# Layer norm tail on two engines, first block of y kept in SBUF across a stage seam, and three PSUM banks for the transposes of y

### What does this kernel compute?

```python
# 16 batch rows of x: 512 tokens x 512 features
def layer0(x, ctx, mask):                      # cross attention, 16 heads, 77 keys
    ...
    resid = x + context @ Wo + bo
    mu = mean(resid); var = mean((resid - mu) ** 2)
    return (resid - mu) * rsqrt(var + 1e-5) * gamma + beta        # "y"

def mamba(y):
    h = y * rsqrt(mean(y * y) + 1e-5) * norm_w                    # "rinv" is this rsqrt
    zxbcdt = h @ in_proj_w                                        # z | x | B | C | dt
    dt = softplus(dt + dt_bias); xBC = silu(conv4(x | B | C))
    ...                                                           # selective scan over 512 tokens, 16 heads of 64, state 128
    u = rms(scan_out * silu(z)) * gnorm_w
    return y + u @ out_proj_w

def layer1(h, enc): ...                        # layer norm and a second cross attention
out = layer1(mamba(layer0(x, ctx, mask)), ctx)
```

### What does the change do?

- Layer 0, the last seven blocks: gamma and beta of blocks 57, 59, 61 and 63 are done by DVE, the others by POOL as before. ACT sums the squares of the last eight blocks behind the next `normalise` of its slot, not ahead of it. The projections of blocks 59, 61 and 63 write the QUERY bank.
- The seam: y and rinv of the first row and the four copies of the identity (`eyes`) are loaded by layer 0's SyncE program, once the last query has been projected, into buffers that mamba keeps. Mamba scales y ahead of splitting the first part of the weights. High and low parts of the z weights are made later: by ACT behind `tap_cb(b, 1)`, by DVE behind the convolution of B.
- Mamba, each row: the turns of y write banks X, Y, ZX, X, not 0, 1, 0, 1. DVE splits blocks 0 and 1 ahead of the first scan, 2 and 3 ahead of the second. `outputs` of tile 6, which writes bank Y, waits for the split of block 1.
- Buffers are laid out in another order in mamba and layer 1.

```diff
+        DRAIN = SLOTS - 8
+        def by_vector(i):
+            return i > DRAIN and (i - DRAIN) % 2 == 1
+        def shifted_at(i):
+            if by_vector(i):
+                return late_shifted, (i - DRAIN) // 2
+            return shifted, sum(not by_vector(j) for j in range(i))
+        def out_bank(i):
+            return QUERY if i > SLOTS - PROJECT and i % 2 else OUT
...
             def project(i):
-                w.wait_ge(summed, i - 1)
+                w.wait_ge(summed, i - 1 if out_bank(i - 1) == out_bank(i) else i - 2)
+                if out_bank(i) == QUERY:
+                    w.wait_ge(q_ready, SLOTS - 1)
...
-                if 0 <= t - SQUARE < SLOTS:
+                if 0 <= t - SQUARE < DRAIN:
                     square(t - SQUARE)
...
                 if 0 <= t - NORM < SLOTS:
                     normalise(t - NORM)
+                if DRAIN <= t - SQUARE < SLOTS:
+                    square(t - SQUARE)
...
# vector, end of layer 0
+                if 0 <= t - NORM < SLOTS and by_vector(t - NORM):
+                    i = t - NORM
+                    w.wait_ge(normed, i)
+                    e.tensor_tensor(y[:, i % YR, :], y[:, i % YR, :], gamma[:], ALU.mult).then_inc(late_scaled.sem, 1)
+                    w.wait_ge(late_scaled, (i - DRAIN) // 2)
+                    e.tensor_tensor(y[:, i % YR, :], y[:, i % YR, :], beta[:], ALU.add).then_inc(late_shifted.sem, 1)
# gpsimd
-                if 0 <= t - NORM < SLOTS:
+                if 0 <= t - NORM < SLOTS and not by_vector(t - NORM):
# sync, layer 0
                 if t == SLOTS:
                     w.wait_ge(q_summed, last(rows - 1))
+                    w.wait_ge(rinv_stored, 0)
+                    e.dma_start(first_y[1][:], scratch["rinv"][0]).then_inc(first_loaded.sem, 16)
+                    for q in range(TQ):
+                        w.wait_ge(y_stored[q], 0)
+                        e.dma_start(first_y[0][:, q, :], scratch["y"][0, :, q, :]).then_inc(first_loaded.sem, 16)
+                    for c in range(TQ):
+                        e.dma_start(first_y[2][:, c, :], a["eye"]).then_inc(first_loaded.sem, 16)
                     e.dma_start(win, wide(a["Win"])).then_inc(win_loaded.sem, 16)
...
+def mamba_first(nc, ctx, prefix):
+    return [ctx.enter_context(nc.sbuf_tensor(f"{prefix}_{n}", shape, F32)) for n, shape in (("y", [P, TQ, D]), ("ri", [P, TQ]), ("eyes", [P, TQ, P]))]
# mamba
+    TURNS = (X, Y, ZX, X)
...
                 def outputs(b, m):
+                    if m == MI - 2 and b + 1 < rows:
+                        w.wait_ge(yt_low, (b + 1) * TQ + 1)
...
                 def turn_y(b, q):
-                    w.wait_ge(eyes_loaded[0])
                     w.wait_ge(y_scaled, b * TQ + q)
-                    if q >= 2:
-                        w.wait_ge(yt_low, b * TQ + q - 2)
-                    elif q:
-                        w.wait_ge(xp_ready, b * MI - 1)
-                    else:
-                        w.wait_ge(x_conv, b * MI - 1)
+                    if q == 0:
+                        w.wait_ge(x_conv, b * MI - 1)
+                    elif q == 1:
+                        w.wait_ge(w_ready, b * MI - 3)
+                    elif q == 2:
+                        w.wait_ge(xp_ready, b * MI - 1)
+                    else:
+                        w.wait_ge(yt_low, b * TQ)
                     for k in range(KT):
-                        done = e.transpose(ps[:, q % 2, k * P:(k + 1) * P], ...)
+                        done = e.transpose(ps[:, TURNS[q], k * P:(k + 1) * P], ...)
...
# scalar
-                split_weights(0)
                 for q in range(TQ):
                     scale_y(0, q)
+                split_weights(0)
...
                         tap_cb(b, 0)
                         if t < 0:
-                            split_weights(2)
                             e.activation(am[:], alog, ACT.Exp).then_inc(am_exp.sem, 1)
...
                         tap_cb(b, 1)
+                        if t < 0:
+                            split_weights(2)
...
# vector
                     for b in batch_at(t, 0):
                         convolve(b, 3, ZX, (BC - XC) // P, 1, cb_tap, b, 1, cb_conv)
+                        if b == 0:
+                            split_weights(2)
                         w.wait_ge(decay, b)
...
                     for b, m in tile_of(t - 1):
                         weigh_x(b, m)
-                        for q, j in ((0, 0), (1, 1)):
+                        for j in range(2):
                             for b1 in made_ready(t):
-                                split_y(b1, q)
+                                split_y(b1, 2 * j)
+                                split_y(b1, 2 * j + 1)
                             scan(b, m, j)
                     if t < 0:
-                        split_y(0, 0)
-                        split_y(0, 1)
+                        for q in range(TQ):
+                            split_y(0, q)
...
                     for b in made_ready(t):
-                        split_y(b, 2)
-                        split_y(b, 3)
                         if t < 0:
                             split_weights(1)
-                            for loaded in eyes_loaded:
-                                w.wait_ge(loaded)
...
                             e.tensor_scalar(am[:], am[:], -1.0, None, ALU.mult).then_inc(am_ready.sem, 1)
-                            split_weights(2)
```

More of the change, by code:

```diff
@@ L288, in sync_program, with layer0 @@
                     w.wait_ge(stored[r], (n - 1 - r) // RING)
-def layer0(nc, a, scratch, first_x, first_wq, shared, rows):
+def layer0(nc, a, scratch, first_x, first_wq, shared, first_y, rows):
     SLOTS = rows * KT
@@ L347, in layer0 @@
         normed, scaled, shifted, squared = (s.one(n) for n in ("normed", "scaled", "shifted", "squared"))
+        late_scaled, late_shifted = s.one("late_scaled"), s.one("late_shifted")
         rms_ready, rinv_log, rinv_guess, rinv_step, rinv_stored = s.one("rms_ready"), s.one("rinv_log"), s.one("rinv_guess"), s.one("rinv_step", 4), s.dma("rinv_stored")
+        first_loaded = s.dma("first_loaded", TQ + 1 + TQ)
         win_loaded, constants_loaded = s.dma("win_loaded"), s.dma("constants_loaded", 8)
         block = ctx.enter_context(nc.Block())
+        DRAIN = SLOTS - 8
         def last(b):
             return b * KT + KT - 1
+        def by_vector(i):
[6 more added lines that the diff above has]
+            return QUERY if i > SLOTS - PROJECT and i % 2 else OUT
         @block.tensor
@@ L396, in project @@
                     w.wait_ge(c_low, b * KT + k)
-                    done = mm3(e, ps[:, OUT, :], [c_[:, b % 2, k, q * P:(q + 1) * P] for c_ in cs], [w_[:, k, :] for w_ in wo], k == 0, k == KT - 1)
+                    done = mm3(e, ps[:, out_bank(i), :], [c_[:, b % 2, k, q * P:(q + 1) * P] for c_ in cs], [w_[:, k, :] for w_ in wo], k == 0, k == KT - 1)
                 done.then_inc(projected.sem, 1)
@@ L441, in square @@
                 w.wait_ge(rms_ready, b - 1)
-                w.wait_ge(shifted, i)
+                w.wait_ge(*shifted_at(i))
                 w.wait_ge(squared, i - 1)
@@ L510, in add_rest @@
                 w.wait_ge(normed, i - RR)
-                e.tensor_tensor(res[:, i % RR, :], ps[:, OUT, :], xb[:, i % XR, :], ALU.add).then_inc(summed.sem, 1)
+                e.tensor_tensor(res[:, i % RR, :], ps[:, out_bank(i), :], xb[:, i % XR, :], ALU.add).then_inc(summed.sem, 1)
                 w.wait_ge(summed, i)
@@ L553, in vector_program @@
                     add_rest(t - PROJECT)
+                if 0 <= t - NORM < SLOTS and by_vector(t - NORM):
+                    i = t - NORM
+                    w.wait_ge(normed, i)
+                    w.wait_ge(gamma_loaded)
+                    w.wait_ge(beta_loaded)
+                    e.tensor_tensor(y[:, i % YR, :], y[:, i % YR, :], gamma[:], ALU.mult).then_inc(late_scaled.sem, 1)
+                    w.wait_ge(late_scaled, (i - DRAIN) // 2)
+                    e.tensor_tensor(y[:, i % YR, :], y[:, i % YR, :], beta[:], ALU.add).then_inc(late_shifted.sem, 1)
         @block.gpsimd
@@ L599, in gpsimd_program @@
                     e.tensor_tensor(y[:, i % YR, :], y[:, i % YR, :], gamma[:], ALU.mult).then_inc(scaled.sem, 1)
-                    w.wait_ge(scaled, i)
+                    w.wait_ge(scaled, shifted_at(i)[1])
                     e.tensor_tensor(y[:, i % YR, :], y[:, i % YR, :], beta[:], ALU.add).then_inc(shifted.sem, 1)
@@ L684, in sync_program @@
             w.wait_ge(rinv_stored, rows - 1)
+            w.wait_ge(first_loaded)
             w.wait_ge(win_loaded)
@@ L699, in mamba_constants, with mamba @@
     return part(P, KT), part(P, MI), part(P, NCONV, TAPS), part(P, NCONV), part(P, MI), part(HM, 1), part(HM, 1)
-def mamba(nc, a, scratch, shared, next_, rows):
+def mamba_first(nc, ctx, prefix):
```

(41 more changed lines are left out.)

### Where does the old version spend its time?

One profiled execution on the slowest core, in us unless ns is written; L12 is line 12 of the kernel. 1 busy time (PEld: TensorE's weight loads), 2 busy tenths in 40 slices (PEclk: granted clock), 3 DMA queues, 4 the chain that ended last, 5 costly groups with the idle time before them and its releaser, 6 DMA issues. The chain is left out here.

```text
span 3173.6 us, 48865 instructions
## 1 busy us (share of the span) xinstructions
PE 2989.7 (94%) x17936; PEld 2232.7 (70%) x17936; DVE 2229.5 (70%) x3541; ACT 1507.9 (48%) x3252; POOL 1727.1 (54%) x1605
## 2 busy tenths in 40 slices
PE   8799999993999999999999999999999689999998
PEld 7655555552777787778777777777787567777775
DVE  3388899983877777778777777777777666666643
ACT  2257777764333333333433333333333267666663
POOL 0148999984666765676567666766675411111110
PEclk9999999996999999999999999999999889999999
DMA  5323333331322232223223312322232554444523
GB/s 192 113 66 102 101 109 103 106 129 60 116 73 84 90 105 84 84 91 104 73 83 103 104 60 86 114 93 71 79 119 81 158 149 129 141 141 148 157 77 99
DMA packets 198941, 331.48 MB, mean 104 GB/s; under 512 B 50592, under 2 KB 87072, under 8 KB 198192
## 3 DMA queue, kind: packets, MB, share of 16 engines
q1 hardware_dynamic: 198272, 327.58, 32.3%
q10 hardware_dynamic: 432, 0.79, 0.1%
HBM read 249.98 MB, written 78.32 MB: 103 GB/s over the span
## 5 line engine op out<-in xcount | busy, mean ns | idle before, releaser
L94 PE MATMUL mb_ps<-mb_yh,mb_wih 128*128 128x512 f32 (+1 forms) x1216 | 496.5, 408 | 15.3 <-DVE mb_cv L1111 10.9
L95 PE MATMUL mb_ps<-mb_yl,mb_wih 128*128 128x512 f32 (+1 forms) x1216 | 483.1, 397 | 0.0
L96 PE MATMUL mb_ps<-mb_yh,mb_wil 128*128 128x512 f32 (+1 forms) x1216 | 481.6, 396 | 0.0
L1111 DVE SCALAR_TENSOR_TENSOR mb_cv<-mb_ps,shared,mb_cv 128x511 f32<-128x511 f32 (+2 forms) x480 | 356.1, 742 | 84.1 <-ACT mb_cv L982 70.5
L1271 POOL TENSOR_TENSOR mb_xw<-mb_xp,shared 128x192 f32<-128x192 f32 x256 | 214.9, 856 | 338.2 <-DVE shared L1149 239.8
L1683 POOL TENSOR_TENSOR l_sc<-l_sc,l_rs 128x616 f32<-128x616 f32 x64 | 77.9, 1217 | 515.9 <-DVE l_rs L1661 515.9
L1278 POOL TENSOR_TENSOR shared<-shared,mb_g 128x512 f32<-128x512 f32 x256 | 324.7, 1288 | 0.0
L1149 DVE TENSOR_TENSOR_SCAN shared<-shared,mb_eyes 128x512 f32<-128x512 f32 x256 | 317.6, 1277 | 0.2 <-DMA shared<-scratch_decay 0.2
L1263 POOL TENSOR_TENSOR shared<-shared 128x512 f32<-128x512 f32 x128 | 165.7, 1295 | 255.3 <-DVE shared L1120 255.3
L1284 POOL TENSOR_TENSOR shared<-mb_ct,shared 128x384 f32<-128x384 f32 x256 | 296.8, 1179 | 0.0
L94 PEld LDWEIGHTS mb_ps<-mb_yh,mb_wih 128*128 128x128 f32 (+1 forms) x1216 | 224.0, 184 | 82.9 <-DVE mb_cv L1111 17.9
(11 more groups left out here) (236 smaller groups left out, 7391.7 us busy)
## 6 DMA issues: line engine op xcount, KB each, us to landing
shared<-scratch_decay SPq DMA_DIRECT2D x128, 512.0 KB, 5.3
shared<-scratch_prefix SPq DMA_DIRECT2D x128, 384.0 KB, 4.1
first_x<-in_xT SPq DMA_DIRECT2D x64, 256.0 KB, 2.6
l_xb<-in_x SPq DMA_DIRECT2D x64, 256.0 KB, 3.1
scratch_y<-l_y SPq DMA_DIRECT2D x64, 256.0 KB, 3.4
mb_y<-scratch_y SPq DMA_DIRECT2D x64, 256.0 KB, 4.8
scratch_o<-mb_y SPq DMA_DIRECT2D x64, 256.0 KB, 4.7
early_o_in<-scratch_o SPq DMA_DIRECT2D x64, 256.0 KB, 6.0
```

The source lines that it names most:

```text
L94: e.matmul(out, w[0], x[0], start=start, stop=False)
L95: e.matmul(out, w[0], x[1], start=False, stop=False)
L96: return e.matmul(out, w[1], x[0], start=False, stop=stop)
L1111: e.scalar_tensor_tensor(out=cv[:, ring, n:S], in0=ps[:, bank, 0:S - n], scalar=cw[:, j, k:k + 1], in1=cv[:, ring, n:S], op0=ALU.mult, op1 ...
```

### How fast was the old version?

| what | before |
|---|---|
| time, median of 3 runs (lowest, highest) | 3176.33 us (3176.02, 3177.12) |
| profiled execution's own time | 3175.65 us |
| span of the profile | 3173.6 us |
| PE busy, mean granted clock | 2989.7 us (94%), 0.978 |
| DVE, ACT, POOL busy | 2229.5, 1507.9, 1727.1 us |
| PE busy in 700 to 730, 730 to 760, 760 to 790, 790 to 800 us | 21.7, 0.0, 17.0, 5.2 us |
| granted clock in 740 to 770, 770 to 780, 780 to 790, 790 to 800 us | 0.50, 0.65, 1.00, 0.53 |

### Faster or slower?

Run time went down by 1.3%.

The changed kernel takes 3135.47 us (median, 3134.47 to 3136.83) against 3176.18 us before: the ratio is 0.9873, with a 95% interval from 0.9857 to 0.9889, so it is 40.7 us faster. The profiled execution took 3135.84 us, its span is 3134.0 us (3173.6 before).

What follows compares the result with a forecast made beforehand. PE was taken as busy for 94% of the span, so only its standstills could yield: 3176 us less 23 at the seam and 13 in the rows gave 3140 us, with a range from 3129 to 3155 us.

Steps and rivals of the forecast that it cites:

- 23 at the seam: From layer 0's end into mamba's start: 14 us for the tail, 4 for y, 5 for z weights, together 23 us.
- 13 in the rows: Mamba's 15 rows: the third bank removes 19.5 us of turn waits, 6 us come back, leaving 13 us.
- the listed waits of the turns: Mamba's rows: PE's turns of y wait 11.8 + 7.7 = 19.5 us over 15 rows; the third bank removes all.
- a new wait at the projection of C: Mamba's rows: this projection needs all four splits, which DVE does behind the first scan; some 0.4 us a row returns.
- the risk of the change: Mamba's rows: DVE's two splits ahead of the scan hold up the scan by 2.5 us in every row, 38 us.
- End of layer 0, forecast 14 us: Layer 0's tail: normalise ahead of square and two of four blocks on DVE save 14 us.
- layer norm factors 6 us sooner: Layer 0's tail: factors come some 6 us earlier because POOL no longer does block 59 and the rest ahead.
- 10 us, not 18, for the last four blocks: Layer 0's end, normalise to last root: some 10 us, not 18, with two of the four blocks on DVE.
- a possible loss: Layer 0's tail: DVE and POOL could slow each other; no size given.
- y of the first row loaded ahead, forecast 4 us: Mamba's start: with y already in SBUF, the wait of about 4 us for it goes.
- z weights moved, forecast 5 us: Mamba's start: low parts stand 4.85 us ahead of the dt chain, ACT's high parts as long; moving them saves 5 us.
- The way to a slower kernel that was feared: Mamba's rows: splits delay scan, POOL's weights and last tile's state, 38 us against the seam's 20; 3190 us; slower 0.02.

### Why the forecast of 3140 us held, and where its sum was off

**The main cause** of the 40.7 us is that TensorE no longer stops between the four turns (transposes) of y in each of mamba's rows, where it waited for DVE to free one of the two banks. With the three banks and the new order of splits alone, nothing else changed, the kernel took 3153.54 us, 21.6 us less than the unchanged one on the same chip, and a row took 105.60 us, not 107.06. In the changed kernel's trace a row takes 105.47 us, which makes 23.9 us over 15 rows. The shorter end of layer 0 comes next. From ACT's last copy of c (layer 0's attention result) to its last root (the end of the last rms factors) the changed kernel takes 38.4 us; with the old end put back this stretch took 50.1 us, and the kernel 3150.08 us.

The forecast saw the right places and mechanisms: 36 us of gain, 23 at the seam and 13 in the rows. The traces show 15.6 and 23.9. That the total came within 5 us of the measured time is luck in good part: the sum is 7.4 us too high at the seam and 10.9 us too low in the rows.

**Rows, forecast 13 us, shown 23.9.** The forecast took the listed waits of the turns (19.5 us over 15 rows) and gave 6 us back, 0.4 us a row, for a new wait at the projection of C. The first step is the one that is far off, by 8 us; the second is off by 2.

- A listed wait is smaller than the time it costs. From the start of one turn to the start of the next PE has 1.14 us of work, and before the change the turns stood 1.82, 1.73 and 1.71 us apart: 1.84 us lost, 27.6 us over 15 rows, where the three listed waits add up to 1.28 us. A 512-column matmul of this kernel is recorded as 0.39 us long while the next one starts 0.23 us after it, so a stop is counted only from the recorded end. The trace shows it: 0.17 to 0.20 us are missing in each listed wait. The Trainium skill, "TensorE: Matmul & The Clock Gate", section "Step-by-step: what each phase is for", says that in a stream the drain of one matmul overlaps the fill of the next. The Trainium skill, "Perfetto Trace Analysis", section "Tensor Engine Instruction (MATMUL, LD_WEIGHTS)", says that the recorded end is estimated from the instruction's size and a delay of SBUF. The trace agrees as far as recorded matmuls overlap by 0.16 us.
- The wait that was given back did not come where it was expected. DVE finished the last splits 0.18 us before PE started the projection of C, and PE lost nothing there: the projection starts 0.32 us behind the instruction ahead of it, as before the change. This holds only with the new order. With the banks kept and the splits in the old order, PE waited 0.57 us a row for them at the projection and 0.30 us ahead of `outputs` (a tile's products of the scan, which stand just before it); a row took 106.33 us, and the kernel 3148.01 us. The forecast weighed the order as the risk of the change; it is 0.86 of the 1.59 us that a row gains.
- Some 0.25 us a row did come back elsewhere (1.84 - 1.59). 0.14 us stand ahead of the fourth turn, which starts 1.28 us behind the third: it must wait for DVE's split of block 0, and the trace lists no idle time, since this wait hides under the recorded end of the matmul ahead. The rest fits the longer waits of PE for a convolution on DVE (6.0 us listed over 15 rows, 2.5 before) and for ACT (2.4 us, 0.3 before).

**End of layer 0, forecast 14 us, net 9.2, by itself 11.7.** The forecast's two steps were layer norm factors 6 us sooner and 10 us, not 18, for the last four blocks. The first was met: 6.0 us between the old and the new end. The last four blocks took 12.4 us, so this step is the one that failed. Most of what lies between the 11.7 us of the new end by itself and the net 9.2 is a late load of x, told below. Two things stood at nothing in its sum, though the first was named as a possible loss; no run separates what each cost. DVE and POOL hold each other up when both work on y: the same addition of beta took 0.69 us on DVE alone at 728.68 us and 1.63 us beside POOL, and POOL's took 1.74 us, not 1.26. And the square of block 60 waits at 740.11 us for POOL to take the sums of the row before, an operation of 0.55 us that stands behind the same blocks. These are the lines, DVE's first and POOL's below, as the changed kernel's timelines have them:

```profile
728.68 0.69 DVE L584 TENSOR_TENSOR l_y<-l_y,l_beta 128x512 f32<-128x512 f32 x1
...
738.36 1.63 DVE L584 TENSOR_TENSOR l_y<-l_y,l_beta 128x512 f32<-128x512 f32 x1
```

```profile
737.70 1.74 POOL L632 TENSOR_TENSOR l_y<-l_y,l_beta 128x512 f32<-128x512 f32 x1
739.53 0.55 POOL L619 TENSOR_SCALAR l_rms<-l_ms 128x4 f32<-128x4 f32 x1
```

The Trainium skill, "SBUF — State Buffer", section "SBUF: two separate sides", describes the pair of ports that DVE and GpSimd share as a lock held for a whole instruction: the later one stands still. The trace agrees in the main: DVE's multiplication ends at 738.32 us, POOL's addition, started at 737.70, ends 1.12 us behind it (its own length is 1.26), and DVE's next one ends 0.55 us behind POOL's.

**y of the first row loaded ahead, forecast 4 us, net about 1.** Mamba did save the wait: from 12.1 us to 8.0 from its start to the last split, of which 3.2 us are the load and the order of scaling (with y loaded by mamba again, and all else kept, 11.2 us). The remaining 0.9 us is put down to the third bank; no run shows it by itself. But these 1.3 MB stood in SyncE's queue ahead of the input weights and of x for layer 0's last blocks, and GpSimd waited 2.19 us for x at 713 us. With the same loads moved behind the last loads of x that wait was gone and layer 0's end took 36.2 us, not 38.4. The forecast asked what the early load saves and not what it delays.

**z weights moved, forecast 5 us, shown 1.0 to 1.6.** The forecast counted DVE's 4.85 us for the low parts of the z weights, and as much on ACT, as gone from the way to the first tile. With the z weights' parts put back, the stretch from the last split of y to the first x tile took 25.8 us, against 24.2. DVE does the same 4.86 us, then the same convolution of the first x tile; the parts only changed places within one serial chain of one engine. What went is DVE's idle time of 1.50 us ahead of that convolution. ACT's high parts had cost some 0.4 us where they were: before the change ACT was done with them at 783.2 us, and DVE's input for the exponential came at 782.85. The medians with and without the move differ by 4.3 us, which the intervals don't resolve.

The way to a slower kernel that was feared, the scan held up by two splits so that the state of the last tile comes late, is not seen: no wait of PE on it stands in the list of 800 to 2400 us.

Open is why the profiles of the experiments were 2.5 to 3.9 us late at the end of layer 0, most of it already at 240 us, and so the exact share in the time of each term under 4 us; these were sized by stretches of the traces. Of the seam's 15.6 us, 1.3 belong to a TensorE clock that rose earlier behind its start on the first z projection (3.2 us with the new turns alone, 5.7 before), and no edit of the seam is needed for that.

### What carries over to other kernels?

When TensorE stops briefly many times, measure a stop by the distance of the instructions on both sides less their distance in an undisturbed place, not by the listed idle time: here 1.84 us a row stood behind 1.28 listed. Moving work within one engine's serial chain gains only the idle time that it fills, so ask what stands ahead of the instruction that the others wait for. A load put ahead of need delays whatever is behind it in the same queue: place it behind the last load that the running stage needs.

### What did the runs show of the hardware?

TensorE's granted clock was 0.50, the lower of its two levels (1.2 and 2.4 GHz), from mamba's start to the last split of y in both kernels. From there to the first x tile it was 0.85 after the change and 0.77 before. Its rise behind that split was not sooner (4.0 us after PE's first projection began, 3.2 before). But PE then stood still for 4.96 us ahead of the z projection, not 8.26, and ran at the low level for 2.7 us behind it, not 5.7. That slow stretch differs between profiles of the same code: with only the turns changed PE stood for 8.24 us and ran slow for 3.2.

The early loads kept the DMA engines full for longer; they were full before as well (a share of 0.99 over the 16 us that end 2 us ahead of the last copy of c). In the 4 us from that copy on their share was 0.35 at 100 GB/s before, 0.99 at 331 GB/s with the early loads, and 0.35 at 98 GB/s with these loads moved behind x. That is where x for the last blocks came late.
